# Four moves at the two ends of a kernel for input mixing and a low-rank expert layer

## What was changed

Opening. Only quarters 0 and 1 of pair 0's mixing stand ahead of the first product; quarters 2 and 3 follow it. The first product is reordered (`first_product`): all its high-by-high passes, then high by low without the side columns, then low by high, then the side columns' low part. The high part of A11 is made in two halves, one for each tile. The matmul for the biases of all rows moves behind the first product, and its copy and store to DRAM (`keep_biases`) with it. The first four rows of biases come from ScalarE, which scales `bias_k` by four columns of `att`, and from one matmul with ones that sums over the experts. On ScalarE and VectorE, the splitting of B21 moves ahead of A12 and A22, and ScalarE's negation of T2 behind them.

Loads. The x tiles of a later pair are asked for when the mixing matmuls have read the buffer, rather than when the bias is added, both tiles first and their biases after.

End. The last pair runs P4 (A22) ahead of P5 (S1), and P3 (S4) last into a bank of its own, with both `up` of the pair's first tile behind P4 and those of the second inside P3. Output rows of that pair are stored in four quarters, each when it is done.

```diff
-    def mixing_bias(t, m):
-        sp.dma_start(bias_sb[m][:, :].rearrange("p (s r) -> p s r", s=2),
-                     bias_dram.rearrange("s (t r) -> t s r", t=NT)[t, :, :].partition_broadcast(P)
-                     ).then_inc(bias_in[m], 16)
-    def next_x(n, m):
-        sp.wait_ge(y_ready, 4 * n + m - 1)
-        sp.dma_start(x_sb[m][:, :], x_t[2 * n + m, :, :]).then_inc(x_in[m], 16)
-    def load_x(n, m):
-        next_x(n, m)
-        mixing_bias(2 * n + m, m)
+    def next_x(n):
+        for m in range(2):
+            sp.wait_ge(mixed, 4 * n + m - 1)
+            sp.dma_start(x_sb[m][:, :], x_t[2 * n + m, :, :]).then_inc(x_in[m], 16)
+    def next_bias(n):
+        for m in range(2):
+            sp.wait_ge(y_ready, 4 * n + m - 1)
+            sp.dma_start(bias_sb[m][:, :].rearrange("p (s r) -> p s r", s=2),
+                         bias_dram.rearrange("s (t r) -> t s r", t=NT)[2 * n + m, :, :].partition_broadcast(P)
+                         ).then_inc(bias_in[m], 16)
...
+    next_x(1)
     sp.wait_ge(bias_out, 16)
-    for m in range(2):
-        load_x(1, m)
+    next_bias(1)
     load_residual(0, 0)
-    for m in range(2):
-        load_x(2, m)
+    next_x(2)
+    next_bias(2)
     load_residual(1, 1)
...
         if mixes_after(p):
-            for m in range(2):
-                load_x(p + 2, m)
+            next_x(p + 2)
+            next_bias(p + 2)
...
     over_pairs(sp, lambda: None, lambda: body(1, 1), body)
-    store(NP - 1, 1)
+    for s, half, done in ((0, 0, out11_up), (1, 0, out21_up), (1, 1, out22_up), (0, 1, out12_done)):
+        cols = slice(half * BANK, (half + 1) * BANK)
+        sp.wait_ge(done, NP - 2)
+        sp.dma_start(out_rows[NP - 1, s, :, cols], out_sb[1][s][:, cols]).then_inc(out_stored[1][s], 16)
     for k in range(2):
         for s in range(2):
-            sp.wait_ge(out_stored[k][s], 16 * (NP // 2))
+            sp.wait_ge(out_stored[k][s], 16 * (NP // 2) + 16 * k)
...
     pe.wait_ge(att_step, 4)
-    pe.wait_ge(pick_set, 2)
+    pe.wait_ge(pick_set, 1)
     for m in range(2):
     nc.tensor.transpose(mlp_ps[0][0:K, 0:B], att_n[:, :], ident[:, :]).then_inc(att_tr, 1)
-    pe.wait_ge(bk_in, 16)
-    pe.wait_ge(att_t_ready, 1)
-    nc.tensor.matmul(bias_ps, att_t[:, :], bk_sb[:, :], start=True, stop=True).then_inc(bias_mm, 1)
-    keep_warm(1)
-    pe.wait_ge(bias_ready, 1)
-    for b in range(2 * PAR):
-        mm = nc.tensor.matmul(bias_bc[:, b * C:(b + 1) * C], pick_row[:, b * P:(b + 1) * P], bias_rows[:, :],
-                              start=True, stop=True)
-    mm.then_inc(bias_bc_mm, 1)
     keep_warm(2)
+    pe.wait_ge(bias_parts_set, 2 * PAR)
+    nc.tensor.matmul(bias_bc, nc.const_aps.tensor(1.0, (K, P)), bias_parts[:, :], start=True, stop=True
+                     ).then_inc(bias_bc_mm, 1)
...
-    for q in range(4):
+    for q in range(2):
         for j in range(HALF):
             mix_chunk(0, q, j)
-        if q == 1:
-            pe.wait_ge(spread_set, 1)
-            nc.tensor.matmul(pb[:, BANK:], parity[:, :], att_spread[:, :], start=True,
-                             stop=True).then_inc(att_rows_mm, 1)
+    pe.wait_ge(spread_set, 1)
+    nc.tensor.matmul(pb[:, BANK:], parity[:, :], att_spread[:, :], start=True, stop=True
+                     ).then_inc(att_rows_mm, 1)
     SPLITS = ((op_hi, w_hi), (op_hi, w_lo), (op_lo, w_hi))
...
+    def plain_splits(hi, lo, j, begin):
+        for n, (y, w) in enumerate(((hi, w_hi), (hi, w_lo), (lo, w_hi))):
+            yield (y[:, j * P:(j + 1) * P], w, (begin and j == 0 and n == 0),
+                   (not begin and j == HALF - 1 and n == 2))
+    def plain_head(y, w, start, stop, blk, to, j):
+        at = blk * BLOCK + j * BANK
+        nc.tensor.matmul(to[:, LEAD:BANK], y, w[:, at:at + HEAD], start=start, stop=stop,
+                         skip_group_check=True)
+    def plain_tail(y, w, start, stop, blk, to, j, half):
         side = SIDE0 + (half * HALF + j) * SD
+        tail = bass.AP(w[:, :].tensor, at + HEAD, [[WCOLS, P], [side - at - HEAD, 2], [1, SD]])
+        return nc.tensor.matmul(to[:, BANK:BANK + 2 * SD].rearrange("p (a n) -> p a n", a=2), y, tail,
+                                start=start, stop=stop, skip_group_check=True)
+    def plain_with_side(hi, lo, blk, to, j, half, begin):
+        for y, w, start, stop in plain_splits(hi, lo, j, begin):
+            plain_head(y, w, start, stop, blk, to, j)
+            mm = plain_tail(y, w, start, stop, blk, to, j, half)
         return mm
+    def first_product():
+        hi, lo = op_hi[A11], op_lo[A11]
+        passes = [list(plain_splits(hi, lo, j, True)) for j in range(HALF)]
+        pe.wait_ge(a11_first_set, 1)
+        pe.wait_ge(op_hi_set[A11], 1)
+        pe.wait_ge(w_hi_set[B11], WP)
+        pe.wait_ge(side_hi_set, 1)
+        for j in range(HALF):
+            plain_head(*passes[j][0], B11, pa, j)
+            plain_tail(*passes[j][0], B11, pa, j, 0)
+        for j in range(HALF):
+            if j % (HALF // WP) == 0:
+                pe.wait_ge(w_lo_set[B11], j // (HALF // WP) + 1)
+            plain_head(*passes[j][1], B11, pa, j)
+        pe.wait_ge(op_lo_set[A11], 1)
+        for j in range(HALF):
+            plain_head(*passes[j][2], B11, pa, j)
+            plain_tail(*passes[j][2], B11, pa, j, 0)
+        pe.wait_ge(side_lo_set, 1)
+        for j in range(HALF):
+            plain_tail(*passes[j][1], B11, pa, j, 0)
...
-        wait_operand(A11, p)
         if first(p):
-            pe.wait_ge(side_lo_set, 1)
+            first_product()
+            pe.wait_ge(bk_in, 16)
+            pe.wait_ge(bias_set, 2)
+            nc.tensor.matmul(bias_ps, att_t[:, :], bk_sb[:, :], start=True, stop=True).then_inc(bias_mm, 1)
+            for q in range(2, 4):
+                for j in range(HALF):
+                    mix_chunk(0, q, j)
         else:
+            wait_operand(A11, p)
             pe.wait_ge(plain_out, 1)
-        for j in range(HALF):
-            wait_low(w_lo_set[B11], j)
-            plain_with_side(*a11, B11, pa, j, 0, True)
+            for j in range(HALF):
+                plain_with_side(*a11, B11, pa, j, 0, True)
         pe.wait_ge(a21_hi_set, p + 1)
...
+    def closing(p):
+        wait_operand(A22, p)
+        pe.wait_ge(out22_p7, p - 1)
+        for j in range(HALF):
+            mm = product_with_side(A22, T4, pb, j, 1, False)
+            if j == HALF - 1:
+                mm.then_inc(p4_mm, 1)
+            if j == 2:
+                pe.wait_ge(u2_ready, p - 1)
+                transpose_mid(2 * p)
+        wait_mid(2 * p)
+        up(0, pd, True, up11_mm)
+        pe.wait_ge(y_ready, 4 * NP)
+        up(1, y_ps[1], True, up12_mm)
+        wait_operand(S1, p)
+        pe.wait_ge(out22_up, p - 2)
+        for j in range(HALF):
+            mm = product(S1, T1, pc, j, True)
+            if j == HALF - 1:
+                mm.then_inc(p5_mm, 1)
+            if j == 2:
+                transpose_mid(2 * p + 1, y_ps[0])
+        wait_operand(S4, p)
+        for j in range(HALF):
+            mm = product(S4, B22, y_ps[1], j, False)
+            if j == HALF - 1:
+                mm.then_inc(p3_mm, 1)
+            if j == 1:
+                wait_mid(2 * p + 1)
+                pe.wait_ge(out11_up, p - 1)
+                up(0, pd, True, up21_mm)
+            if j == 2:
+                pe.wait_ge(out22_p5, p - 1)
+                pe.wait_ge(out12_p5, 1)
+                up(1, pc, True, up22_mm)
     def body(p, k):
...
     over_pairs(pe, lambda: plain_pair(0), lambda: plain_pair(1), body)
-    pe.wait_ge(out11_up, NP - 2)
-    transpose_mid(2 * NP - 1)
-    wait_mid(2 * NP - 1)
-    up(0, pd, True, up21_mm)
-    pe.wait_ge(out12_done, NP - 2)
-    up(1, pc, True, up22_mm)
...
     nc.scalar.copy(att_t[:, :], mlp_ps[0][0:K, 0:B]).then_inc(att_t_ready, 1)
-    act.wait_ge(bias_mm, 1)
-    nc.scalar.copy(bias_rows[:, :], bias_ps).then_inc(bias_ready, 1)
-    act.wait_ge(bias_ready, 1)
-    act.dma_start(bias_dram.rearrange("s (b c) -> b s c", b=B),
-                  bias_rows[:, :].rearrange("b (s c) -> b s c", s=2)).then_inc(bias_out, 16)
+    act.wait_ge(bk_in, 16)
+    act.wait_ge(att_t_ready, 1)
+    for b in range(2 * PAR):
+        nc.scalar.activation(bias_parts[:, b * C:(b + 1) * C], bk_sb[:, :], ACT.Copy,
+                             scale=att_t[:, b:b + 1]).then_inc(bias_parts_set, 1)
     place_mix(0, 0)
...
+    def first_a11_high(m, done):
+        act.wait_ge(y_ready, m + 1)
+        cols = (slice(None), slice(None), m, slice(None))
+        nc.scalar.activation(op_hi[A11][:, :].rearrange("p (j m r) -> p j m r", j=HALF, m=2)[cols],
+                             y_block(0, 0).rearrange("p (j m r) -> p j m r", j=HALF, m=2)[cols],
+                             ACT.Copy).then_inc(done, 1)
+    def keep_biases():
+        act.wait_ge(bias_mm, 1)
+        nc.scalar.copy(bias_rows[:, :], bias_ps).then_inc(bias_ready, 1)
+        act.wait_ge(bias_ready, 1)
```

(67 more changed lines are left out.)

## What the kernel has to compute

```python
# x: (128, 64, 1024), cond: (128, 128); K = 8 experts of the mixing, E = 8 of the low-rank layer, R = 16
def cond_layer(x, cond):
    h = gelu(cond @ W0 + b0); h = gelu(h @ W1 + b1)
    att = softmax(h @ W2 + b2)                        # (128, 8)
    agg_w = einsum('bk,koi->boi', att, weight)        # one 64x64 matrix for each b
    agg_b = att @ bias_k                              # one bias of 64 for each b
    return einsum('boi,bih->boh', agg_w, x) + agg_b[:, :, None]

def ffn(y):                                           # D = 1024
    base = einsum('bsd,od->bso', y, base_W)
    probs = softmax(einsum('bsd,ed->bse', y, router_W))
    w = top-2 of probs, divided by their sum          # zero for the other six experts
    mid = einsum('bsd,edr->bser', y, lora_A) * w
    return base + 2 * einsum('bser,erd->bsd', mid, lora_B)

out = x + ffn(cond_layer(x, cond))
```

## The kernel as it stood

| | before |
|---|---|
| median of 3 runs | 962.78 us |
| profiled execution: time / span | 962.68 / 960.9 us |
| TensorE matmuls busy | 951.2 us (99%), 5765 instructions |
| VectorE / ScalarE / GpSimd busy | 743.2 / 236.9 / 294.4 us |
| share of TensorE in the chain of waits that ended last | 98% |
| TensorE busy, 14.00 to 20.10 us | 5.17 of 6.10 us, granted clock 1.00 |
| TensorE busy, 950.50 to 957.00 us | 5.54 of 6.50 us, granted clock 1.00 |
| TensorE's longest waits after its first matmul | 1.0 us on `mid_lo`, 0.9 us on `w_lo`, 0.7 us on `p` |

### Profiler output for the unedited kernel

One profiled execution on the slowest core, in us unless ns is written; L12 is line 12 of the kernel. 1 busy time (PEld: TensorE's weight loads), 2 busy tenths in 40 slices (PEclk: granted clock), 3 DMA queues, 4 the chain that ended last, 5 costly groups with the idle time before them and its releaser, 6 DMA issues.

```text
span 960.9 us, 17804 instructions
## 1 busy us (share of the span) xinstructions
PE 951.2 (99%) x5765; PEld 878.3 (91%) x5765; DVE 743.2 (77%) x1641; ACT 236.9 (25%) x541; POOL 294.4 (31%) x228
## 2 busy tenths in 40 slices
PE   8999999999999999999999999999999999999997
PEld 6998999999999999999999999999999999999996
DVE  5877877877777877778777778777778777788774
ACT  5444212222222222222222122222122222222210
POOL 3002333133332133332233331333321333322331
PEclk9999999999999999999999999999999999999999
DMA  8666234333334332344242343332343323443311
GB/s 350 184 200 181 72 115 139 112 113 104 103 115 136 108 116 91 103 128 129 96 130 76 115 136 113 111 108 99 115 136 110 113 96 107 119 135 93 132 46 44
DMA packets 46694, 116.04 MB, mean 121 GB/s; under 512 B 20433, under 2 KB 20561, under 8 KB 45521
## 3 DMA queue, kind: packets, MB, share of 16 engines
q1 hardware_dynamic: 45824, 111.54, 35.2%
q0 software_dynamic: 576, 4.19, 2.1%
q10 hardware_dynamic: 272, 0.03, 0.0%
HBM read 77.97 MB, written 33.59 MB: 116 GB/s over the span
## 4 chain that ended last, share of the span: by engine, by line
PE 98%; DVE 1%; ACT 0%; issue 0%; POOL 0%; POOLq 0%; DVEq 0%; ACTq 0%
PE pc L499 17%; PE pa L510 13%; PE pb L510 13%; PE y_ps L471 12%; PE pb L513 9%; PE pa L513 9%; PE pd L499 9%; PE pd L554 4%; PE pc L554 4%; PE pc L536 1%; PE pd L536 1%; PE pa L524 1%; PE pb L524 1%; PE pd L544 1%; PE pa L527 1%; PE pb L527 1%
## 5 line engine op out<-in xcount | busy, mean ns | idle before, releaser
L471 PE MATMUL y_ps<-mix_w,x_sb 128*128 128x128 f32 x1024 | 193.9, 274 | 0.0
L394 POOL TENSOR_TENSOR out_sb<-out_sb,u 128x512 f32<-128x512 f32 x90 | 127.8, 1450 | 202.2 <-DVE u L1109 202.2
L471 PEld LDWEIGHTS y_ps<-mix_w,x_sb 128*128 128x128 f32 x1024 | 167.9, 190 | 12.3 <-issue 0.5
L364 POOL TENSOR_TENSOR ya<-ya 128x512 f32<-128x512 f32 x30 | 39.9, 1331 | 380.0 <-DVE ya L1014 380.0
L1014 DVE TENSOR_TENSOR ya<-y_ps,bias_sb 128x512 f32<-128x512 f32 x128 | 87.8, 687 | 37.5 <-PE y_ps L471 33.8
L499 PE MATMUL pc<-w_hi,s_hi 128*128 128x512 f32 x240 | 99.1, 413 | 0.0
L510 PE MATMUL pa<-w_hi,a_hi 128*128 128x376 f32 x240 | 94.6, 394 | 0.7 <-ACT p L825 0.7
L499 PE MATMUL pc<-w_hi,s_lo 128*128 128x512 f32 x240 | 94.4, 393 | 0.0
L499 PE MATMUL pc<-w_lo,s_hi 128*128 128x512 f32 x240 | 93.8, 391 | 0.0
L817 ACT ACTIVATE mid_hi<-pd 128x128 fp32r<-128x128 f32 x62 | 17.2, 278 | 273.2 <-PE pd L544 273.2
L810 ACT ACTIVATE exps<-logits,neg_max 128x8 f32<-128x8 f32 x64 | 19.3, 301 | 264.5 <-DVE neg_max L1031 264.5
(11 more groups left out here) (214 smaller groups left out, 2553.7 us busy)
## 6 DMA issues: line engine op xcount, KB each, us to landing
x_sb<-in_x SPq DMA_DIRECT2D x64, 512.0 KB, 3.8
out_sb<-in_x SPq DMA_DIRECT2D x64, 512.0 KB, 4.4
out<-out_sb SPq DMA_DIRECT2D x64, 512.0 KB, 2.8
w_raw<-in_base_t SPq DMA_DIRECT2D x5, 1024.0 KB, 11.3
w_raw<-neg POOLq DMA_DIRECT2D x4, 1024.0 KB, 10.4
bias_sb<-bias_rows SPq DMA_DIRECT2D x62, 64.0 KB, 4.8
w_raw<-in_side SPq DMA_DIRECT2D x1, 544.0 KB, 6.8
lb_raw<-in_lora_b SPq DMA_DIRECT2D x1, 512.0 KB, 14.1
```

Source lines behind the costliest of these rows:

```text
L364: nc.gpsimd.tensor_tensor(y_block(0, 1), y_block(0, 1), y_block(0, 0), ALU.subtract).then_inc(s3_set, 1)
L394: nc.gpsimd.tensor_tensor(o, o, u2[:, :], ALU.add).then_inc(done, 1)
L471: mm = nc.tensor.matmul(y_ps[q % 2][:, j * P:(j + 1) * P], x_sb[m][:, c * P:(c + 1) * P], mix_w[m][:, :], start=True, stop=True)
```

## Timing with the edit

New time over old: 0.9981, so close to no change.

The changed kernel takes 961.01 us, the median of 19 runs (960.53 to 961.53), beside 962.76 us (962.24 to 963.49, 19 runs) before: a ratio of 0.9981, 95% interval 0.9975 to 0.9987. That is 1.75 us less, 0.18%. Its profiled execution took 961.31 us, 1.37 us less than that of before (962.68 us); no trace shows the other 0.38 us.

A forecast was written before the change was run, and what follows sets the result against it. TensorE, busy 99% of the span, was taken to bound the kernel, so only its end waits and what follows its last matmul could be won: 962.8 - 1.3 - 1.5 = 960.0 us, 8 in 10 between 958.9 and 962.0.

The forecast's parts named there:

- The end: Last pair: routing hides under P5, `up` fits inside P3, TensorE ends about 1.1 us sooner, last store 3.0 to 2.6: 1.5 us.
- The opening: Before and behind pair 0's first product: start 3.7 us sooner, less work moved behind it leaves 1.5, less 0.2: 1.3 us.
- so the product starts 3.7 us sooner: Opening: first product, at 20.02 us before, starts after a half copy on ScalarE ending about 16.3 us.
- The two quarters of mixing and the bias matmul: Opening, behind the first product: quarters cost TensorE about 1.8 us, the bias matmul 0.3 to 0.4 us, leaving 1.5 us.
- the two bias additions: Opening, VectorE: held by `att_spread` until 14.35 us, then two additions of 0.75 us bring 15.85.
- The stall at pair 1's matrices: Pair 1's first tile: ScalarE's matrices should come about when TensorE asks; 0.2 us taken off.
- The loop: Between opening and end: TensorE has no waits there, so asking for x sooner gives nothing.
- The strongest way to the other side: Opening: TensorE idles 2 to 3 us before the first product, clock may fall from 2.4 to 1.2 GHz; about 964 us.
- The price of 4 us: Opening: at 1.2 GHz the first product (3.55 us) and the mixing behind it take some 4 us more.

## Looking back

### Why the prediction held at the end and failed at the opening

The forecast was 960.0 us, 8 in 10 between 958.9 and 962.0 us, with chances of 0.74 for faster by over 0.2%, 0.21 for within 0.2% and 0.05 for slower. The kernel takes 961.01 us beside 962.76 us: faster, within the range, but by 0.18%, so the outcome that was given 0.21 came about and not the one given 0.74. The sum was 2.8 us, 1.3 at the opening and 1.5 at the end; the kernel gained 1.75 us. The range held because it was wide enough to lack one of the two gains, not because both terms were right; to that extent the hit is luck.

The main cause of the gain is the new end. Between the two profiled executions it gives 1.42 us, and all that lies ahead of it takes 0.12 us back, which makes the 1.3 us between their spans (960.9 and 959.6 us).

- **The end, said to give 1.5 us: right, term by term.** From the start of `u2`, an addition of VectorE just ahead of the reordered part of the last pair, to the end it is 17.10 us before and 15.68 us after, 1.42 us less: 0.98 us ahead of the last addition's end (1.1 us said), 0.44 us behind it, where the last store is half as large (0.4 us said). With this part alone the kernel took 961.50 us beside 962.63 us. The mechanism is the one named: with the product of A22 (P4) ahead of that of S1 (P5), the routing of the last tile runs under P5. TensorE, which waited 1.0 us for the middle values before, is busy for 12.26 of the 12.28 us up to its last matmul. The shares of the new order and of the smaller stores are read from traces; they were not run apart.
- **The opening, said to give 1.3 us: wrong.** With the opening and the loads alone the kernel took 962.51 us beside 962.63 us (ratio 0.9998, 0.9989 to 1.0008), and in the profiled execution of the whole change the kernel is 0.12 us behind at the last pair's `u2`. The step that failed is "so the product starts 3.7 us sooner": the first block product starts 2.4 us sooner, at 17.64 us, not 16.3. The two quarters of mixing and the bias matmul that now follow it cost 1.98 and 0.36 us (1.8 and 0.3 to 0.4 said), so that 2.34 us are given back behind the product and almost nothing is left.
- **Why 17.64 and not 16.3.** The prediction took VectorE, busy with `att_spread`, as what holds the two bias additions, and the mixed quarters as come earlier. VectorE was free at 14.12 us, but its second addition waited 0.94 us more for TensorE's mixing and started at 15.97 us, and the high part of A11 was done at 17.11 us. For TensorE's own work ahead of the product there was no term. The new bias matmul took 1.22 us, the 16 mixing matmuls 3.71 us (16 of them take 1.95 us from 17.14 us on in the kernel before), and the matmul that makes `att_rows` 1.71 us, 0.5 us of it behind the moment at which the operands were there. The kernel before ran its own first 16 partly at full rate in the profiled execution, in 2.58 us.
- **At its beginning TensorE is at half rate.** In the run with two more filling matmuls (`keep_warm`: work without use, to keep TensorE busy) three of these, of 512 columns, take 1.28 us, 427 ns each or 1.2 columns a nanosecond, which is 1.2 GHz. The page "TensorE: Matmul & The Clock Gate" of the Trainium skill, in the section "Wait — 56ns, not 53.3ns?", gives 426.7 ns for 512 columns at 1.2 GHz; by that, the trace agrees. The profile's granted clock reads 1.00 in this first stretch all the same, so the rate has to be read from the durations there. It is later, in the runs with 18 more filling matmuls, that the granted clock shows half rate as well (0.50 from 14.20 to 15.20 us).
- **But the half rate is not why the opening gives nothing.** With filling matmuls that brought mixing to full rate (29 more in the kernel before, 33 more in the changed one), the changed one's first product still started 2.46 us sooner, counted from the first matmul of the `att` rows: 6.67 against 9.13 us, and 2.34 us followed it again. The kernel before gains as much from the full rate as the changed one, 2.6 and 2.7 us. At half rate the changed kernel's mixing starts 1.5 us sooner and lasts 1.1 us longer; at full rate it starts only 0.5 us sooner (2.87 against 3.33 us behind that matmul, by the records) and its second tile waits for its matrices from ScalarE until 4.26 us. What the old order had to lose was small from the start: TensorE waited there for 0.93 us ahead of the first product. That this bounds the gain is argued from the traces. With the biases made as before and all the rest changed, the kernel took 961.12 us, as with the new way.
- **The stall at pair 1's matrices, said to cost 0.2 us: about right.** The pair of mixing matmuls there took 0.46 instead of 0.22 us, behind a gap of 0.09 us, 0.33 us together.
- **The loop, said to give nothing: in line with the rows.** From A21's product of pair 0 to the last `u2` the changed kernel loses 0.34 us (0.22 ahead, 0.12 behind), all but a rounding of it at that stall. The earlier loads were not run alone.
- **The strongest way to the other side, a fall from full to half rate ahead of the first product: its picture was wrong.** TensorE was at half rate up to about 15 us in the kernel before too, and in the changed kernel it did not idle 2 to 3 us before the product but worked up to it, and was at full rate in nearly all of it. The price of 4 us was named for the product and the mixing behind it, where no run had half rate. Ahead of the product, from the first matmul of the `att` rows on, half rate cost 2.7 us in the changed kernel (9.38 against 6.67 us with the filling matmuls) and 2.6 us in the kernel before (11.76 against 9.13 us).

Not settled: the medians of the parts (1.13 and 0.12 us) leave 0.5 us of the 1.75 us open. The moment at which full rate comes differs between executions: the same opening had its first product at 20.02 us in one execution and at 20.85 us in another. With the new opening alone ten executions lay within 0.41 us, and those of the kernel before within 1.50 us, so that the new opening may spare the kernel its longest times; this is not shown.

### What to carry to other kernels

Moving work behind the first big product of the engine that bounds a kernel does not take it off that engine. Here the first product started 2.4 us sooner and 2.34 us of work then followed it. So count first the engine's idle time ahead of that product (0.93 us here), and only then the sooner start. Price the first microseconds at the rate that their own rows show, on both sides of the comparison. At a kernel's end it can be otherwise: putting the product that a long dependent chain needs ahead of one that nothing waits for, with smaller last stores, won 1.4 us of the predicted 1.5.

### What the runs showed of the hardware

- TensorE's change to full rate came at very different moments of like executions. The 128-column mixing matmuls take 421 ns each ahead of it and 275 ns behind it. By them it came at about 15.2 us in one execution and 17.0 us in another of the same opening, and at 15.6 us with one gap filled. In the first of these TensorE had been busy for 3.87 of the 4 us from 4 to 8 us, still at half rate. In four executions with 16 filling matmuls in a row from 2.50 us on, these took 6.16 to 6.75 us in the chain of waits, less than 16 times 427 ns (6.83 us), so full rate came near their end.
- An idle stretch of 2.19 us was followed by half rate: four small matmuls took 1.02 us (0.61 us without the gap), at a granted clock of 0.50. An idle stretch of 0.93 us ahead of the first product in the kernel before was not (granted clock 1.00, and the product's matmuls at full rate).
- Some of VectorE's operations take several times their time beside GpSimd's splitting of the weights. With the filling matmuls, the scaling of `att` (128x8) fell into it, took 2.33 us instead of 0.23 us and ended with it (14.79 and 14.77 us). The spreading of `att`, now behind it, took 0.68 us instead of 1.97 us. Others kept their time beside it: in the kernel before, `scaled` (128x512, from `pc`) took 0.69 us at 9.39 us. What tells the two kinds apart was not tested. The timeline of the changed kernel with 33 more filling matmuls:

```profile
10.03 4.74 POOL L357 TENSOR_TENSOR w_lo<-w_raw,w_hi 128x1024 fp32r<-128x1024 f32 x2
...
12.46 2.33 DVE L1059 TENSOR_SCALAR att<-exps,att 128x8 f32<-128x8 f32 x1
...
18.33 0.68 DVE L1072 TENSOR_TENSOR att_spread<-own_tile,att 128x512 f32<-128x512 f32 x1
```
